# The second image of a GroupNorm and attention kernel loaded in one piece by SyncE behind the first

## The edit

The first two hunks take the loads of image 1 from ScalarE's first eight steps (28 in the loop over `c`, 4 as `coming`). The third has SyncE issue the same 32 loads, each of two rows and 256 KB, after it has waited for the third of the four loads of image 0. Loads of later images stay as they were.

```diff
@@ schedule / step
-                if 0 <= img < IMAGES - 1 and row < LAG:
+                if 1 <= img < IMAGES - 1 and row < LAG:
                     coming = (img + 1, 1 - par, ROWS - LAG + row)
                 elif 0 <= img < IMAGES - 2 and row >= LAG:
                     coming = (img + 2, par, row - LAG)
...
-                if bring is not None:
-                    if 0 <= i < 2 * UNROLL:
-                        for c in range(i, CHUNKS - LAG // LOAD_ROWS, 2 * UNROLL):
-                            bring(i, 1, 1, c * LOAD_ROWS)
-                    if coming is not None and row % LOAD_ROWS == 0:
-                        bring(i, *coming)
+                if bring is not None and coming is not None and row % LOAD_ROWS == 0:
+                    bring(i, *coming)
...
@@ block.sync
             for part in range(LOADS):
                 sp.dma_start(image[:, 0, part * LB:(part + 1) * LB, :],
                              x_img[0, :, part * LB:(part + 1) * LB, :]).then_inc(first_in[part], 16)
+            sp.wait_ge(first_in[LOADS - 2], 16)
+            for row in range(0, ROWS, LOAD_ROWS):
+                sp.dma_start(image[:, 1, row:row + LOAD_ROWS, :],
+                             x_img[1, :, row:row + LOAD_ROWS, :]).then_inc(loaded[1], 16)
```

## The computation

```python
def _L0_conv_ref(x, W_qkv, b_qkv):            # x: 16 x 64 x 256 x 128, float32
    B, G, L, C = x.shape
    H = 2
    c = C // H
    scale = C ** 0.5
    qkv = jnp.einsum('bglc,dc->bgld', x, W_qkv) + b_qkv
    qkv = qkv.reshape(B, G, L, 3, H, c).transpose(3, 0, 1, 4, 2, 5)
    q, k, v = (qkv[0], qkv[1], qkv[2])
    score = jnp.einsum('bghlc,bghmc->bghlm', q, k) / scale
    score = jax.nn.softmax(score, axis=-1)
    out = jnp.einsum('bghlm,bghmc->bghlc', score, v)
    return out.transpose(0, 1, 3, 2, 4).reshape(B, G, L, C)

def _gn(v, G=32, eps=1e-5):                   # statistics over a whole image and 4 channels
    ...
x = x + _L0_conv_ref(_gn(x), W_qkv, b_qkv)
```

## Where the time went without the edit

| what | before |
|---|---|
| median of the runs | 3863.12 us |
| profiled execution, its own time | 3873.13 us |
| its span | 3871.2 us |
| busy, PE / DVE / ACT / POOL | 98% / 98% / 78% / 46% |
| chain that ended last | PE 93%, DVE 2%, DMA 2%, issue 2% |
| mean granted TensorE clock | 0.997 |

### Profiler output for the unedited kernel

The page is one execution under the profiler, slowest core; times in us unless marked ns, Lnnn a source line. Parts: engine busy times, 40 slices in busy tenths (PEclk is TensorE's granted clock), DMA queues, the critical chain, the costliest instruction groups (busy, mean ns, idle before and its releaser), DMA issues.

```text
span 3871.2 us, 126226 instructions
## 1 busy us (share of the span) xinstructions
PE 3781.4 (98%) x44133; PEld 2995.0 (77%) x44133; DVE 3778.0 (98%) x6114; ACT 3037.4 (78%) x8193; POOL 1787.6 (46%) x2065
## 2 busy tenths in 40 slices
PE   4999999999999999999999999999999999999998
PEld 2777777777777777777777777777777777777777
DVE  5999999999999999999999999999999999999999
ACT  2777888778888878778787877887878877888886
POOL 1444444444444444444444444444444444444444
PEclk9999999999999999999999999999999999999999
DMA  7999999999999999999999999999999999999999
GB/s 196 219 212 213 216 214 214 215 215 215 215 214 217 219 212 215 214 214 214 212 213 214 213 217 213 213 218 215 215 216 216 217 213 213 214 196 181 180 181 176
DMA packets 2442225, 813.91 MB, mean 210 GB/s; under 512 B 2179072, under 2 KB 2441600, under 8 KB 2441600
## 3 DMA queue, kind: packets, MB, share of 16 engines
q1 hardware_dynamic: 2311040, 679.97, 98.5%
q10 hardware_dynamic: 130560, 125.86, 12.5%
HBM read 134.42 MB, written 134.22 MB: 69 GB/s over the span
## 4 chain that ended last, share of the span: by engine, by line
PE 93%; DVE 2%; DMA 2%; issue 2%; POOL 1%; ACT 1%; SPq 0%; ACTq 0%; POOLq 0%; DVEq 0%
PE s_pair L271 27%; PE qk_bank L249 27%; PE o_bank L287 19%; PE v_bank L259 11%; PE xt_bank L241 6%; PE v_bank L256 3%; DMA pt_hi<-p_hi 1%; DVE first_bn L439 1%; DVE p_lo L410 1%; POOL p_hi L573 0%; ACT prob L367 0%; DVE neg_max L402 0%; DMA image<-in_x_dram 0%; SPq L207 0%; DVE o_norm L429 0%
## 5 line engine op out<-in xcount | busy, mean ns | idle before, releaser
L573 POOL TENSOR_SCALAR p_hi<-prob 128x1024 f16<-128x1024 f32 x1024 | 1073.1, 1048 | 2075.1 <-ACT prob L367 1827.4
L367 ACT ACTIVATE prob<-s_pair,neg_max 128x256 f32<-128x256 f32 x4096 | 1612.7, 486 | 18.3 <-issue 9.4
L410 DVE SCALAR_TENSOR_TENSOR p_lo<-prob,p_hi 128x1024 f16<-128x1024 f32 x1024 | 1477.4, 1443 | 50.6 <-POOL p_hi L573 26.3
L347 ACT ACTIVATE qk<-qk_bank,b_in 128x256 f32<-128x256 f32 x2048 | 860.3, 471 | 744.0 <-PE qk_bank L249 744.0
L402 DVE TENSOR_REDUCE neg_max<-s_pair 128x4 f32<-128x1024 f32 x1024 | 1238.6, 1210 | 20.3 <-PE s_pair L271 19.4
L271 PE MATMUL s_pair<-qk 64*128 64x256 f32 x8192 | 1164.5, 403 | 1.4 <-ACT qk L347 1.4
L249 PE MATMUL qk_bank<-xc,w_norm 128*128 128x256 f32 x4096 | 1160.7, 406 | 0.0
L249 PEld LDWEIGHTS qk_bank<-xc,w_norm 128*128 128x128 f32 x4096 | 695.3, 189 | 393.4 <-issue 335.6
L287 PE MATMUL o_bank<-v_hi,pt_lo 128*128 128x65 f16 x8192 | 850.2, 193 | 37.7 <-issue 25.5
L271 PEld LDWEIGHTS s_pair<-qk 64*128 64x128 f32 x8192 | 706.4, 186 | 220.0 <-issue 171.4
L287 PE MATMUL o_bank<-v_lo,pt_hi 128*128 128x65 f16 x8192 | 851.6, 194 | 0.0
(11 more groups left out here) (71 smaller groups left out, 1640.6 us busy)
## 6 DMA issues: line engine op xcount, KB each, us to landing
out_dram<-y_ring SPq DMA_DIRECT2D x512, 256.0 KB, 3.7
image<-in_x_dram ACTq DMA_DIRECT2D x480, 256.0 KB, 3.6
pt_hi<-p_hi SPq DMA_TRANSPOSE x1024, 4.1
pt_lo<-p_lo SPq DMA_TRANSPOSE x1024, 3.7
image<-in_x_dram SPq DMA_DIRECT2D x4, 2048.0 KB, 16.3
w_in<-in_L_conv_W_qkv_dram SPq DMA_DIRECT2D x1, 192.0 KB, 2.4
b_in<-in_L_conv_b_qkv_dram SPq DMA_DIRECT2D x3, 0.5 KB, 2.1
```

Of the source, the lines that this page charges most:

```text
L347: ins = act.activation(qk[:, v % 2, t, :], qk_bank[:, t * TOK:(t + 1) * TOK], ACT.Identity, bias=b_in[:, t:t + 1])
L367: ins = act.activation(prob[:, m, c:c + TOK], s_bank[m][h][:, a * TOK:(a + 1) * TOK], ACT.Exp, bias=neg_max[:, m, h, a:a + 1])
L410: dve.scalar_tensor_tensor(out=p_lo[:, v % 2, :], in0=prob[:, v % 2, :], scalar=P_SCALE, in1=p_hi[:, v % 2, :], op0=ALU.mult, op1=ALU.subt ...
L573: pool.tensor_scalar(p_hi[:, v % 2, :], prob[:, v % 2, :], P_SCALE, 1.0, ALU.mult, ALU.mult).then_inc(phi_done, 1)
```

## Timing with the edit

New time over old: 0.9958, so close to no change.

| | before | after |
|---|---|---|
| median | 3865.29 us (3862.29 to 3874.12, 7 runs) | 3851.56 us (3846.23 to 3856.13, 7 runs) |
| ratio after / before | | 0.9958, 95% interval 0.9946 to 0.9971 |
| profiled execution: time, span | 3873.13, 3871.2 us | 3852.68, 3850.8 us |
| busy PE / DVE / ACT / POOL | 98 / 98 / 78 / 46% | 98 / 98 / 79 / 46% |

The kernel is faster by 13.7 us by the medians, by an interval of 11 to 21 us. The two profiled spans differ by 20.4 us, because the profiled execution of before was one of its slower ones. The forecast was worked out from the three-run median, 3863.12 us; over seven runs it is 3865.29.

The account below looks back on a forecast made before the run. The prediction took the first dozen steps as not yet bound by the engines, and later steps as TensorE alone at 3.66 us each. Of 20.4 us lost it expected 16 back: 3863 - 16 = 3847 us, between 3840 and 3856.

Parts of the forecast that it names:

- The start-up loses about 20.4 us against the pace: First twelve steps: at 3.66 us a step, step 0's scores would start at 72.2 us, but start at 51.80.
- The first transpose takes 8.65 us, 4.77 us of unexplained wait follow.: First attention steps: transposes of p share DMA engines with 32 loads; TensorE starts the first values product at 75.33 us.
- The loads fit into the silent stretch, from 29 to 53 us.: Before the first step: 8.4 MB at 350 GB/s take 24 us; the first transpose is issued at 61.91.
- The last quarter of the first image isn't held up.: SyncE's queue: the first image's last part stands ahead of the new loads; VectorE needs it only at about 30.5 us.
- TensorE's clock falls because it idles.: TensorE, 72 to 92 us: idled, it falls to a granted clock of 0.76; scores take 2.01 us instead of 1.06.
- Of 20.4 us, 16 come back: Start-up: 16 us return; slow matmuls in steps 0 and 1 cost 2 to 3 us, first transposes some 4 each.
- ScalarE's waits behind its own issues and the slow transposes: First attention steps: ScalarE waits 7.8 us behind its issues; VectorE waits 11.8 us and GpSimd 20.2 us for transposes.
- The way to the other side: Start-up: new loads stall the first image's last quarter or the transposes; nothing gained, or 3868 us; slower had chance 0.03.

## Afterwards

### Why the prediction was right

**The cause.** The 8.4 MB of the second image shared the DMA engines with the first transposes of p, and TensorE had to wait for those. With the same loads moved ahead of the first step, into a stretch in which the DMA engines were silent, the median fell from 3865.29 to 3851.56 us. Of what the 32 loads issued by ScalarE in the first eight steps cost, the bytes are about three quarters and the issues a quarter: the first twelve steps took 63.3 us before, 48.6 us when 32 tiny loads of 16-byte segments took the places of the old ones (the image itself loaded early), and 44.1 us with the change. Each is read from one profile (a second one of before gave 61.2 us). The medians of runs taken side by side agree: 3870.08 us before, 3856.63 with the tiny loads, 3852.33 with the whole image loaded early by ScalarE and nothing in the steps, so 4.3 us of 17.7 for the issues. The transposes landed in 9.1 and 11.9 us (median, 60 to 80 us) before, in 3.4 and 4.1 us with the tiny loads, in 3.6 and 3.3 us with the change. This fits the Trainium skill, "DMA: Bandwidth & Descriptors", section "Queues, rings and completion order": each DMA engine takes turns between the queues that have work for it, a packet at a time, so a queue of one's own gives no DMA engine of one's own.

**The forecast of 3847 us** was 4.6 us too low and inside its range of 3840 to 3856. Part of its nearness is luck, as two of its terms were off in ways that offset each other: the loss of 20.4 us was that of one slow profile (18.3 us in a second one), and the 4.4 us that were to stay behind were 1.1.

**"The start-up loses about 20.4 us against the pace"** (of 3.66 us a step from step 12 on). Right for that profile. A second profile of the kernel before shows the scores of step 0 at 51.69 us and of step 12 at 113.87: 18.3 us above twelve steps of 3.66 us.

**"The first transpose takes 8.65 us, 4.77 us of unexplained wait follow."** The reading was incomplete, and the cause it belongs to was right: the 4.77 us were the wait for the second transpose of the same step, issued at 63.38 us and landed 11.9 us later, at 75.3, when TensorE's first values product starts.

**"The loads fit into the silent stretch, from 29 to 53 us."** Right: 350 GB/s without a gap up to about 53 us, and the first transpose issued at 60.04.

**"The last quarter of the first image isn't held up."** Right: VectorE's 128 statistics took 24.90 us in one piece in both traces. With the early loads issued by ScalarE, on a queue of its own, VectorE did wait 0.91 us for the last quarter and step 0 started 0.8 us later. So the place behind the first image in SyncE's queue kept that quarter on time; but the median was 3852.33 us all the same, and the gain doesn't need it.

**"TensorE's clock falls because it idles."** Before, TensorE had no matmul from 68.2 to 75.33 us, and its granted clock was 0.50 (1.2 GHz) from 72 to 80 us. In the changed kernel its longest wait in that stretch was 0.4 us; the granted clock from 72 to 92 us was 1.00 instead of 0.76, and the scores behind the first values product took 1.06 us instead of 2.01. The matmuls of the chain that ran slow before (from 75.33 to 81.30 us and from 98.99 to 102.76 us) took about 4 us more than the same ones take at a granted clock of 1.00, an estimate from the chains of the two profiles. It is part of the same loss: no run took the clock alone.

**"Of 20.4 us, 16 come back", 4.4 us staying behind.** The 16 us were too few for the trace and a little too many for the median. In the changed kernel the scores of step 12 start 44.99 us behind those of step 0, only 1.1 us over the pace. Step 0 does cost 5.11 us, with slow matmuls (scores of 2.08 us, although the profile gives a granted clock of 1.00 from 50 to 56 us). But steps 1 and 2 take only 3.05 and 3.13 us, as no values product runs in them yet, and that had been left out; the 4 us of a transpose are hidden behind other work. So 19.2 us came back in the profiled pair. The medians differ by 13.7 us in these runs, and by 17.7 us between the kernel before and the one with the early loads issued by ScalarE (3870.08 and 3852.33 us, other runs). Runs of the kernel before spread over 12 us, so the forecast of 16 lies inside what was measured (11 to 21 us).

**What had been treated as one.** The prediction listed ScalarE's waits behind its own issues and the slow transposes side by side and priced neither. The tiny loads separate them: 4.5 us and 14.7 us.

**The way to the other side** was that the new loads delay the last quarter of the first image, or that the transposes be held behind loads in SyncE's queue. The first cost nothing, as said. The second didn't happen, as the loads had landed at about 53 us and the first transpose was issued at 60.04. But the mechanism is real: with SyncE issuing the full loads in the steps the kernel took 3871.6 us, against 3870.08 for the kernel before, and with SyncE issuing only tiny ones 3862.8 us, against 3870.67.

### What to carry to other kernels

Look at the DMA view of the start before the engines': a silent stretch ahead of the first step is where a bulk prefetch should go, and which engine issues it mattered little here, as both were idle then. Issued on the queue of the first image it stood behind it; issued on another queue it held up the last quarter of the first image, and VectorE waited 0.91 us for it. What a load in a ramp costs is mostly the landing time of small urgent transfers on other queues, so read their median landing time in that stretch, not the mean busy share of the kernel. Don't put bulk loads ahead of urgent transfers in the queue of the engine that issues both, however small they are: here their issues alone cost more (10.1 us) than their bytes (7.8 us).

### What the runs showed of the hardware

- An issue is not free for the engine that makes it. ScalarE needed 0.49 us (median) for a load of 256 segments whether it moved 256 KB or 4 KB, with single ones up to 1.9 us, and 32 of them in the first eight steps cost 4.5 us; on SyncE, ahead of the transposes, 10.1 us.
- Issuing can be paced by what is already under way. The 32 loads of 256 KB, one behind the other in the silent stretch, took 0.67 us each to issue by SyncE and 0.68 us by ScalarE (medians). A transpose took SyncE 1.23 to 2.11 us to issue from 61 to 80 us in the changed kernel, but 3.15 to 5.08 us from 63 to 83 us before, with ScalarE's 256 KB loads in flight, and 1.23 to 1.52 us with the tiny ones.
- The bytes cost 14.7 us when ScalarE issued them in the steps, but 7.8 us when SyncE did, on top of its larger cost of issuing. That the two costs overlap is a reading of ours, not shown.
- In two of eight profiles TensorE ran the scores of step 0 in 1.13 and 1.16 us instead of 2.08, and step 0's maxima began 1 us earlier (53.05 and 52.96 us, against 53.9 to 54.9). The matmuls ahead of them were the same in all eight, and so was the granted clock that the profile gives for 46 to 51 us, 1.00. So that figure does not show every slow matmul at the start.
